# One list of steps in another order: a fused attention and MLP kernel whose five engines walk the same list

**Trace summary.** How to read it: one execution, slowest core, us unless ns; L and a number is a source line. 1 busy time by engine, 2 the same in 40 slices (tenths; PEclk the granted TensorE clock), 3 DMA queues, 4 the chain that set the end, 5 groups by cost and what they waited for, 6 DMA issues and landing times.

```text
span 412.8 us, 7527 instructions
## 1 busy us (share of the span) xinstructions
PE 361.1 (87%) x2560; PEld 287.5 (70%) x2560; DVE 235.8 (57%) x550; ACT 226.1 (55%) x431; POOL 172.9 (42%) x179
## 2 busy tenths in 40 slices
...
GB/s 228 280 319 262 309 296 277 41 119 255 48 109 3 2 88 33 1 2 54 145 48 43 37 36 6 29 27 0 4 3 0 27 1 28 2 0 2 0 27 33
DMA packets 21557, 33.28 MB, mean 81 GB/s; under 512 B 2085, under 2 KB 13287, under 8 KB 21512
## 3 DMA queue, kind: packets, MB, share of 16 engines
...
...
## 4 chain that ended last, share of the span: by engine, by line
PE 69%; DVE 8%; DMA 7%; issue 6%; ACT 5%; POOL 2%; SPq 2%; ACTq 0%; DVEq 0%; POOLq 0%
PE ps L902 43%; PE ps L1020 5%; PE ps L1008 4%; PE ps L965 4%; PE ps L996 4%; PE ps L928 3%; DMA p_qa<-p_m_rows 2%; DMA pq_dram<-p_qk_buf 2%; PE ps L1027 2%; POOL p_hid L537 2%; DMA p_column<-in_columns 2%; DMA pmod_dram<-p_vec 1%; DVE p_stats L707 1%; PE ps L980 1%; ACT p_gelu L686 1%
## 5 line engine op out<-in xcount | busy, mean ns | idle before, releaser
L537 POOL TENSOR_TENSOR p_hid<-p_gelu,p_hid 128x512 fp32r<-128x512 f32 x56 | 72.9, 1306 | 80.7 <-ACT p_hid L695 80.4
L775 DVE TENSOR_REDUCE p_nmax<-ps 128x2 f32<-128x512 f32 x128 | 81.3, 680 | 27.6 <-PE ps L996 27.6
L664 ACT ACTIVATE p_probs<-ps 128x512 f32<-128x512 f32 x128 | 67.7, 607 | 33.9 <-PE ps L1008 32.5
L555 POOL TENSOR_TENSOR x_all<-x_all,p_vec 128x512 f32<-128x512 f32 x32 | 40.9, 1285 | 46.5 <-DMA x_all<-in_x 21.4
L902 PE MATMUL ps<-p_fc_hi,p_hid 128*128 128x256 f32 x256 | 51.3, 287 | 0.4 <-POOL p_hid L537 0.4
L902 PEld LDWEIGHTS ps<-p_fc_hi,p_hid 128*128 128x128 f32 x256 | 40.9, 188 | 3.0 <-POOL p_hid L537 0.9
L686 ACT ACTIVATE p_gelu<-ps,p_column 128x256 f32<-128x256 f32 x64 | 26.8, 470 | 24.9 <-PE ps L902 17.9
L1008 PE MATMUL ps<-p_qa,p_ka 51*128 51x512 f32 x128 | 32.7, 517 | 6.7 <-DMA p_qa<-p_m_rows 4.2
L686 ACT ACTIVATE p_gelu<-ps,p_upb_mod 128x256 f32<-128x256 f32 x48 | 20.0, 470 | 32.4 <-PE ps L902 31.4
L695 ACT ACTIVATE p_hid<-p_gelu 128x512 fp32r<-128x512 f32 x56 | 35.3, 634 | 3.2 <-PE ps L902 2.0
L902 PE MATMUL ps<-p_m_hi,p_fc_hi 128*128 128x256 f32 x128 | 36.8, 288 | 0.0
...
## 6 DMA issues: line engine op xcount, KB each, us to landing
...
```

Of the source, the lines that this page charges most:

```text
L537: pool.tensor_tensor(hid[:, TOOK[of][0], 1, :], gelu_out[:, TOOK[("gelu",) + step[1:]][0], :], hid[:, TOOK[of][0], 0, :].bitcast(F32), ALU ...
L555: pool.tensor_tensor(tiles(m, h), tiles(m, h), vec[:, m // NCH, SHIFT[L], :].rearrange("p (o c) -> p o c", o=1).broadcast_to([P, 2, C]), A ...
L664: act.activation(probs[:, kt, 2 * p + e, :], ps[:, TOOK["s2", a, g, kt, p][e], :], ACT.Exp, scale=SCALE).then_inc(s_exp, 1)
L775: dve.tensor_reduce(nmax[:, u % 2, e, 0, at:at + 2], ps[:, TOOK["s1", a, g, j][e], :].rearrange("p (t n) -> p t n", t=2), axis=AX.X, op=AL ...
```

**Starting point.**

| | us |
|---|---|
| median of 3 runs | 416.91 |
| runs | 414.75, 417.26, 416.91 |
| the profiled execution, its own time | 414.57 |
| span of the profiled execution | 412.8 |
| TensorE busy in the span | 361.1 (87%) |
| VectorE, ScalarE, GpSimd busy | 235.8, 226.1, 172.9 |
| mean granted clock of TensorE | 0.907 of 2.4 GHz |

**Task.**

```
ada = silu(c @ ada1_w + ada1_b) @ ada2_w + ada2_b        # 6 rows of 256
x = x + gate * modulate(layernorm(attention(x, mask)))    # 16 heads of 16
x = x + gate * modulate(layernorm(fc2(gelu(fc1(x)))))     # hidden 1024
emb = silu(c) @ ada_w + ada_b                             # 6 more rows
x = x + gate * (gelu(modulate(layernorm(x)) @ ssm_w1 + b) @ ssm_w2 + b)   # hidden 256
x = x + gate * (gelu_tanh(modulate(layernorm(x)) @ ff_w1 + b) @ ff_w2 + b) # hidden 512
```

**Change tried.** Only the list `ORDER` is replaced. Before and after hold the same 1248 steps, each once; 1219 of them stand at another index. No instruction is added or removed but those that follow from the order: the waits, the buffer numbers, and the loads of ScalarE's function tables. The steps that are moved furthest or that are spoken of below:

- `masks` (VectorE, seven small operations on the mask) stands ahead of `wlo/k` and `qlo/0/0`, which were ahead of it.
- SyncE: `ka/0/0` ahead of `qst/0/1`; `vec/0` ahead of `ka/0/1` and `qa/0/3`, behind which it was; `ldxT/2` and `ldxT/3` in the other order.
- `ada/1` on TensorE no longer stands behind `oT/0/0`; on ScalarE `o/0/0` and `mhi/0/2` stand ahead of `qhi/2/1`, behind which `o/0/0` was.
- The second batch entry's keys and values (`k/1/0`, `k/1/1`, `v/1/0`, `v/1/1`, TensorE's steps number 90, 92, 149, 151) stand at 42, 49, 43 and 50, just behind `upb`; `q/3/0` and `q/3/1` go from 182 and 184 to 63 and 136; their stores and loads on SyncE and their `xlo` on GpSimd go with them.
- The attention of the last two chunks is spread over earlier MLP work, the pieces of ssm and ff of one chunk are less interleaved with `exp`, and from chunk 2 on half 1 goes ahead of half 0.
- ScalarE changes between `exp` and `gelu` so often that 20 table loads stand where 24 stood on lines 664 and 686.

```diff
-    xhi/0/1 xhi/0/0 xlo/0/1 whi/q xlo/0/0 wlo/q q/0/0 xhi/1/1 xhi/1/0 xlo/1/1 ada1 whi/k xlo/1/0 in/ada2 qhi/0/0 wlo/k q/0/1 qlo/0/0 masks
-    qst/0/0 k/0/0 silu q/1/0 qhi/0/1 khi/0/0 qlo/0/1 maskd whi/v klo/0/0 k/0/1 qhi/1/0 biashl kst/0/0 q/1/1 khi/0/1 qa/0/0 qlo/1/0 qst/0/1
-    ada/0 klo/0/1 wlo/v qst/1/0 ka/0/0 qa/0/1 kst/0/1 v/0/0 adaE/0 qhi/1/1 qlo/1/1 s1/0/0/0 s1/0/0/1 max/0/0/0/0 qst/1/1 s1/0/0/2
-    max/0/0/0/1 s1/0/0/3 qa/0/2 max/0/0/1/0 rT/0 rE/0 ldxT/3 max/0/0/1/1 s1/0/1/0 mod/0 max/0/0/2/0 v/0/1 ka/0/1 max/0/0/2/1 ldxT/2
-    max/0/0/3/0 s1/0/1/1 qa/0/3 max/0/0/3/1 max/0/1/0/0 vec/0 mT/0/0 mhi/0/0 max/0/1/0/1 s1/0/1/2 mlo/0/0 vev/0/1 md/0/0 s1/0/1/3
...
-    max/0/2/3/0 mhi/0/1 pv/0/0/1 ld/ff1 in/ssm1 mlo/0/1 max/0/2/3/1 md/0/1 qhi/2/1 in/ff1 o/0/0 qlo/2/1 mT/0/2 s1/0/3/1 mhi/0/2
-    max/0/3/0/0 oT/0/0 qst/2/1 ld/fc2 s1/0/3/2 ld/xt0 in/fc2 on/0/0 ada/1 xhi/3/0 mlo/0/2 xhi/3/1 max/0/3/0/1 md/0/2 max/0/3/1/0
-    max/0/3/1/1 split/ssm1 ld/ssm2 in/xt0 max/0/3/2/0 ld/ff2 max/0/3/2/1 ld/xt1 in/xt1 s2/0/1/0/0 split/ff1 adaE/1 s1/0/3/3 s2/0/1/0/1
-    exp/0/1/0/0/0 max/0/3/3/0 exp/0/1/0/0/1 upb in/ff2 max/0/3/3/1 exp/0/1/0/1/0 exp/0/1/0/1/1 in/ssm2 mT/0/3 s2/0/1/1/0 upbs shift/1/1/1
...
-    s2/1/1/0/0 Ohi/0/0 pv/1/0/1 Olo/0/1 exp/1/1/0/0/0 Olo/0/0 shift/1/2/1 s2/1/1/0/1 exp/1/1/0/0/1 proj/0/0 exp/1/1/0/1/0 xlo/3/0
-    exp/1/1/0/1/1 o/1/0 pv/1/1/0 xlo/3/1 bn/1/0/0 s2/1/1/1/0 cen/1/0/0 rstd/1/0/0 k/1/0 exp/1/1/1/0/0 exp/1/1/1/0/1 s2/1/1/1/1 upd/1/0/0
-    khi/1/0 k/1/1 qa/2/1 exp/1/1/1/1/0 klo/1/0 T1/0/0 khi/1/1 kst/1/0 proj/0/1 klo/1/1 T1hi/0/0 shift/2/0/0 exp/1/1/1/1/1 kst/1/1 T1lo/0/0
...
-    mlo/2/0 O/1/1 max/2/1/0/0 md/2/0 gelu/ssm/0/1/0 O/1/0 max/2/1/0/1 s1/2/1/1 hh/ssm/0/0/0 v/1/0 max/2/1/1/0 Ohi/1/0 lo/ssm/0/0/0
-    max/2/1/1/1 s1/2/1/2 Ohi/1/1 v/1/1 Olo/1/0 hh/ssm/0/1/0 s2/2/0/0/0 Olo/1/1 dn/ssm/0/0/0 lo/ssm/0/1/0 vev/1/1 vev/1/0 max/2/1/2/0
...
-    lo/ff/0/1/1 max/2/2/3/0 oT/2/0 max/2/2/3/1 dn/ff/0/1/0 y/ff/0/0 res/ff/0/0 mT/2/2 dn/ff/0/1/1 on/2/0 out/0/0 cen/1/1/0 mT/2/1 s1/2/3/0
-    mhi/2/1 y/ff/0/1 s1/2/3/1 res/ff/0/1 q/3/0 upd/1/1/0 out/0/1 mlo/2/1 qhi/3/0 max/2/3/0/0 md/2/1 T1/1/0 mhi/2/2 mlo/2/2 q/3/1 T1hi/1/0
...
-    rstd/2/3/1 gelu/ssm/3/0/0 upd/2/3/1 hh/ssm/3/0/0 bn/3/3/1 lo/ssm/3/0/0 rstd/3/3/1 dn/ssm/3/0/0 z/3/3/1 y/ssm/3/0 shift/3/3/1 T2/3/1
-    res/ssm/3/0 T2hi/3/1 bn/4/3/0 T2lo/3/1 rstd/4/3/0 up/ssm/3/1/0 z/4/3/0 shift/4/3/0 T3/3/0 gelu/ssm/3/1/0 T3hi/3/0 hh/ssm/3/1/0
-    T3lo/3/0 lo/ssm/3/1/0 up/ff/3/0/0 dn/ssm/3/1/0 up/ff/3/0/1 gelu/ff/3/0/0 y/ssm/3/1 hh/ff/3/0/0 res/ssm/3/1 lo/ff/3/0/0 gelu/ff/3/0/1
-    bn/4/3/1 hh/ff/3/0/1 rstd/4/3/1 dn/ff/3/0/0 lo/ff/3/0/1 z/4/3/1 T3/3/1 shift/4/3/1 dn/ff/3/0/1 T3hi/3/1 T3lo/3/1 y/ff/3/0 up/ff/3/1/0
-    res/ff/3/0 out/3/0 up/ff/3/1/1 gelu/ff/3/1/0 hh/ff/3/1/0 lo/ff/3/1/0 gelu/ff/3/1/1 hh/ff/3/1/1 dn/ff/3/1/0 lo/ff/3/1/1 dn/ff/3/1/1
-    y/ff/3/1 res/ff/3/1 out/3/1
...
+    xhi/0/0 xhi/0/1 xlo/0/0 whi/q xlo/0/1 wlo/q q/0/0 xhi/1/1 xhi/1/0 xlo/1/1 ada1 xlo/1/0 qhi/0/0 in/ada2 whi/k masks q/0/1 wlo/k maskd
+    q/1/0 silu qlo/0/0 qhi/0/1 whi/v qst/0/0 qlo/0/1 k/0/0 qhi/1/0 wlo/v q/1/1 khi/0/0 klo/0/0 qlo/1/0 kst/0/0 k/0/1 qhi/1/1 biashl
+    qst/1/0 v/0/0 ada/0 qa/0/0 qlo/1/1 vev/0/0 ka/0/0 qst/0/1 khi/0/1 qst/1/1 klo/0/1 qa/0/1 v/0/1 adaE/0 kst/0/1 s1/0/0/0 vev/0/1
+    s1/0/0/1 max/0/0/0/0 rT/0 s1/0/0/2 rE/0 max/0/0/0/1 s1/0/0/3 mod/0 ldxT/2 max/0/0/1/0 qa/0/2 s1/0/1/0 max/0/0/1/1 max/0/0/2/0 s1/0/1/1
+    ldxT/3 max/0/0/2/1 vec/0 ka/0/1 max/0/0/3/0 s1/0/1/2 max/0/0/3/1 qa/0/3 max/0/1/0/0 xhi/2/1 mT/0/0 xhi/2/0 max/0/1/0/1 xlo/2/1
+    s1/0/1/3 mhi/0/0 max/0/1/1/0 mlo/0/0 xlo/2/0 s1/0/2/0 max/0/1/1/1 md/0/0 max/0/1/2/0 s1/0/2/1 ld/proj max/0/1/2/1 q/2/0 ld/fc1 in/proj
...
+    s1/0/2/3 s1/0/3/0 max/0/2/3/0 exp/0/0/1/1/1 in/ssm1 xhi/3/1 max/0/2/3/1 s1/0/3/1 pv/0/0/1 xhi/3/0 max/0/3/0/0 ld/ff1 max/0/3/0/1
+    s1/0/3/2 ld/fc2 in/ff1 mT/0/2 max/0/3/1/0 ada/1 o/0/0 max/0/3/1/1 mhi/0/2 qhi/2/1 in/fc2 max/0/3/2/0 ld/xt0 max/0/3/2/1 mlo/0/2
+    qlo/2/1 md/0/2 xlo/3/0 ld/ssm2 ld/ff2 qst/2/1 in/ssm2 ld/xt1 s1/0/3/3 xlo/3/1 adaE/1 s2/0/1/0/0 oT/0/0 in/ff2 exp/0/1/0/0/0
+    max/0/3/3/0 upb exp/0/1/0/0/1 split/ssm1 on/0/0 in/xt0 max/0/3/3/1 split/ff1 k/1/0 in/xt1 upbs v/1/0 khi/1/0 klo/1/0 rT/1 s2/0/1/0/1
+    rE/1 vev/1/0 kst/1/0 s1/1/0/0 s2/0/1/1/0 exp/0/1/0/1/0 max/1/0/0/0 mT/0/3 k/1/1 mod/1 mhi/0/3 exp/0/1/0/1/1 mlo/0/3 v/1/1 max/1/0/0/1
+    split/fc2 md/0/3 khi/1/1 exp/0/1/1/0/0 klo/1/1 s2/0/1/1/1 s1/1/0/1 vev/1/1 exp/0/1/1/0/1 qa/1/1 pv/0/1/0 max/1/0/1/0 exp/0/1/1/1/0
...
+    max/1/0/3/0 s2/0/2/0/1 o/0/1 s1/1/1/0 max/1/0/3/1 s2/0/2/1/0 exp/0/2/0/1/0 oT/0/1 max/1/1/0/0 exp/0/2/0/1/1 mT/1/0 q/3/0 on/0/1
...
+    s2/1/3/0/0 T2lo/0/0 s1/2/0/3 exp/1/2/1/1/1 q/3/1 exp/1/3/0/0/0 max/2/0/3/0 exp/1/3/0/0/1 upd/2/0/1 s2/1/3/0/1 qhi/3/1 s1/2/1/0
...
+    rstd/2/3/0 gelu/ssm/3/1/0 upd/2/3/0 hh/ssm/3/1/0 lo/ssm/3/1/0 bn/3/3/0 rstd/3/3/0 dn/ssm/3/1/0 z/3/3/0 y/ssm/3/1 shift/3/3/0 T2/3/0
+    res/ssm/3/1 T2hi/3/0 T2lo/3/0 bn/4/3/1 up/ssm/3/0/0 rstd/4/3/1 gelu/ssm/3/0/0 z/4/3/1 hh/ssm/3/0/0 T3/3/1 lo/ssm/3/0/0 T3hi/3/1
+    shift/4/3/1 dn/ssm/3/0/0 T3lo/3/1 up/ff/3/1/0 y/ssm/3/0 res/ssm/3/0 up/ff/3/1/1 bn/4/3/0 rstd/4/3/0 gelu/ff/3/1/0 hh/ff/3/1/0 z/4/3/0
+    gelu/ff/3/1/1 lo/ff/3/1/0 T3/3/0 hh/ff/3/1/1 shift/4/3/0 dn/ff/3/1/0 T3hi/3/0 T3lo/3/0 lo/ff/3/1/1 up/ff/3/0/0 dn/ff/3/1/1
+    gelu/ff/3/0/0 hh/ff/3/0/0 up/ff/3/0/1 y/ff/3/1 lo/ff/3/0/0 res/ff/3/1 gelu/ff/3/0/1 dn/ff/3/0/0 out/3/1 hh/ff/3/0/1 lo/ff/3/0/1
+    dn/ff/3/0/1 y/ff/3/0 res/ff/3/0 out/3/0
```

More of the change, by code:

```diff
@@ L83 @@
[L83 to L86, removed]
@@ L99 @@
-    lo/fc/0/1/2 up/fc/0/1/3 mhi/1/3 mlo/1/3 md/1/3 rstd/3/0/0 dn/fc/0/1/1 gelu/fc/0/1/3 z/3/0/0 hh/fc/0/1/3 s2/1/2/0/0 shift/3/0/0
-    dn/fc/0/1/2 lo/fc/0/1/3 exp/1/2/0/0/0 T2/0/0 exp/1/2/0/0/1 s2/1/2/0/1 s1/2/0/0 T2hi/0/0 dn/fc/0/1/3 max/2/0/0/0 max/2/0/0/1
-    exp/1/2/0/1/0 exp/1/2/0/1/1 T2lo/0/0 s2/1/2/1/0 pv/1/2/0 exp/1/2/1/0/0 bn/2/0/1 exp/1/2/1/0/1 s2/1/2/1/1 cen/2/0/1 rstd/2/0/1
-    up/ssm/0/0/0 ka/1/2 exp/1/2/1/1/0 exp/1/2/1/1/1 upd/2/0/1 s2/1/3/0/0 s1/2/0/1 bn/3/0/1 qa/2/2 s2/1/3/0/1 exp/1/3/0/0/0 pv/1/2/1
@@ L115 @@
-    mhi/2/1 y/ff/0/1 s1/2/3/1 res/ff/0/1 q/3/0 upd/1/1/0 out/0/1 mlo/2/1 qhi/3/0 max/2/3/0/0 md/2/1 T1/1/0 mhi/2/2 mlo/2/2 q/3/1 T1hi/1/0
-    shift/2/1/0 max/2/3/0/1 md/2/2 T1lo/1/0 s1/2/3/2 cen/1/1/1 qhi/3/1 up/fc/1/0/0 upd/1/1/1 max/2/3/1/0 T1/1/1 max/2/3/1/1 up/fc/1/0/1
-    T1hi/1/1 shift/2/1/1 T1lo/1/1 max/2/3/2/0 up/fc/1/1/0 gelu/fc/1/0/0 max/2/3/2/1 qlo/3/0 hh/fc/1/0/0 up/fc/1/0/2 qlo/3/1 gelu/fc/1/1/0
-    qst/3/0 lo/fc/1/0/0 hh/fc/1/1/0 up/fc/1/1/1 gelu/fc/1/0/1 lo/fc/1/1/0 hh/fc/1/0/1 up/fc/1/0/3 gelu/fc/1/1/1 lo/fc/1/0/1 qa/3/0
```

149 lines of the change are left out of this document (81 added, 68 removed).

**Forecast.** TensorE, busy 87% of the span, was taken to bound the kernel, so gains come from its idle and half-clock stretches. Terms −1 (head), −1 (half clock), −5 (middle), −0.4 (tail) sum to −7.4: 416.91 becomes 409.5 us, range 402 to 420.5.

**Effect.** Change in run time: -3.0%.

The changed kernel takes 404.34 us (median of 4 runs, 400.98 to 406.91), the kernel before 417.09; the ratio is 0.970, with an interval of 0.961 to 0.978. The profiled execution took 406.91, the slowest of the four, with a span of 405.1. Some later runs fell in a slower state, over 1.5% above the fastest of their kernel and at a lower granted clock; every ratio here leaves them out, and of the control's four it keeps 398.81 and 400.14. So one order moves by 8 to 10 us from run to run, and what follows is read from both traces.

A forecast was written before the change was run, and what follows sets the result against it.

The forecast's parts named there:

- The sum: Whole kernel: head −1, half-clock stretch −1, middle −5 and tail −0.4 give −7.4 us, so 416.91 becomes 409.5.
- The middle: 86.96 to 367.22 us: less TensorE idle time, −4.5 of 13.5, and fewer table loads, −0.5; −5 us, bounds −9 and 0.
- the list comparison: Middle: TensorE's work between steps against chain length, both orders; shortfalls of about 10 us fall to 2.7, six tenths taken.
- the four table loads: Middle: 24 loads become 20, 5.1 us less of ScalarE, counted only in ScalarE-bound stretches as −0.5 us.
- the second rival: Middle gives its gain back: moved steps wait for buffers or early ka/1 loads hold up qa; −2.4, 414.5 us; chance 0.23.
- The head: Start of the kernel through ada/1: gaps close while delayed stores and loads are mostly covered; −1 us, bounds −3 and +8.9.
- The first rival: Head loses: masks and vec/0 wait on landings ahead of other steps, 8.9 us reach the chain; 419.4 us; chance 0.22.
- one of the prediction's own signs of being wrong: Head: ka/0/1 or the first query load as releaser of a TensorE wait over 4 us.
- The half-clock stretch: 59.54 to 86.96 us, TensorE at clock 0.50: early dense key and value products may end it sooner; −1 us, bounds −3 and 0.
- the third rival: Clock: dense products end the half-clock stretch near 80 us, −3.5, and head gaps close, −3; 405.0 or 403 us; chance 0.10.
- The tail: 367.22 us to the end: dn/ssm/3/1/0 ahead of the matching up steps frees under 1 us; −0.4, bounds −2 and +1.

The follow-up runs named there:

- the control: The changed kernel itself run once more, nothing altered, against the kernel before: 402.51 us, ratio 0.969.
- e4_rest_before: Steps up to and with ada/1 in the changed order, all others in the order of the kernel before: 419.07 us, ratio 1.0015.
- e1_vec0: Changed kernel with vec/0 on SyncE back behind ka/0/1 and qa/0/3: 403.64 us, ratio 0.976 to the kernel before.
- e7_both: Changed kernel with vec/0 back behind ka/0/1 and qa/0/3, and GpSimd's split of fc2 waiting for adaE/1: 401.23 us, ratio 0.965.
- e5: Changed kernel with GpSimd's split of fc2 waiting for adaE/1, and the second batch entry's keys and values late again: 400.95 us, ratio 0.964.
- e10: Kernel before with only the second batch entry's keys and values moved just behind upb: 420.46 us against 416.2; one run counted, no interval.
- e6_tail_before: Changed kernel with GpSimd's split of fc2 waiting for adaE/1, and the tail in the old order, halves exchanged: 402.25 us, ratio 0.969.

**Why the prediction was right.**

The time lies in the range, and on the side that was forecast. The sum was −7.4 and the traces give −7.7 and −15.8, the medians −12.8 and −14.9. That the first trace comes so near to the sum is luck: a head that was 3.5 us longer in that run offsets a middle and a tail that gained 4 us more than was said. And 6.4 and 10.0 us of the gain are less loss at half clock (4.0 and 7.6 without what the new wait takes from it), for which the sum had 1. By its steps:

- **The middle** (−5, measured −7.0 and −6.6): right in place and kind. Idle time fell by 4.4 where 4.5 to 5 was said. Of the steps that the list comparison named, T3/1/0 did wait, 1.75 us; dn/ssm/1/1/0 stands right behind it and waited for nothing, and mT/2/3 (1.07) was not among the four. There the gain lies: between the 1360th and the 1480th matmul idle time fell from 4.0 to 0.9 us (control 0.6), and the waits of the earlier trace rows are gone. That e4_rest_before has all of the old idle time again shows that the order of the rest does it. The other 2.6 and 2.2 us are less busy time; gone is a half-clock dip at 234 us whose loss was 1.7, and the sum had no term for it. Two kinds of new wait came in, where none over 1.3 was said. T2/2/1 waits 1.77 for z beside GpSimd, which nothing in the prediction allows for, and s1/1/1/0 waits 1.13 and 1.46 for a query load; the second rival had such waits, but from the ka/1 loads, and this one stood behind mod/1 and md/0/3. What the four table loads gave by themselves was not tried.
- **The head** (−1): about nothing, as e4_rest_before's ratio and the control say. The first rival's mechanism was there: s1/0/2/0 began at 45.06 and 48.75 where it was 39.78, after waits of 8.86 and 8.03 us on ka/0/1, which is one of the prediction's own signs of being wrong (over 4), and s2/0/0/0/0 at 49.06 and 52.76. That both it and q/2/0 would be done at 48 to 49 holds nearly in the control (49.6), not in the first trace (53.6). By the 220th matmul the delay is covered in the control (59.4 us, 59.1 before), by work that the new order has ready in between. e1_vec0 and e7_both say the same from the other side.
- **The half-clock stretch** (−1): two things of opposite sign that the prediction did not have. adaE/1 collides with GpSimd's split (+4.6 and +4.8 of idle time), and the loss after ada/1 fell from 13.6 to 9.6 and 7.8, some 2.4 of it only because of that idle time. The rest was put down to the early keys and values; that is not shown (e5, e10). The times of 404.3 and 402.5 are nearer to the 403 to 405 of the third rival, which had a chance of 0.10, than to 409.5, and less time at half clock did come with them; only its cause, as the rival had it, stays open.
- **The tail** (−0.4): the step that was mis-sized, −2.4 and −3.6. The place was right: dn/ssm of the later half stands ahead of the up steps. About 1 us of idle time goes with that order in every trace. The rest is not the chain that the prediction weighed: it is that z before the last transpose met GpSimd's lo before (a wait of 2.60 at T3/3/1) and did not in these two traces, as it did in three others of the changed tail (e6_tail_before).
